# Masked attention in one kernel of eight layers: when three layer norms and twelve maxima of the next batch are issued

## The chip, the cores and the metric

The kernel runs on one core of a Trainium2 chip. The core has five engines with instruction queues of their own: TensorE (PE) for matrix products, VectorE (DVE) and GpSimd (POOL) for elementwise work, ScalarE (ACT) for functions such as the exponential, and SyncE (SP), which here only starts DMAs. They meet only through semaphores. The metric is the time of one execution on the device in microseconds (us), as the median of several runs.

## The reference

Four pairs of attention and feed-forward follow one another on x, of shape (4 batches, 512 positions, 128 features). Every one of the eight reads the layer norm of x and adds its result to x:

```python
def _layernorm(x, axis=-1, eps=1e-05):
    m = jnp.mean(x, axis=axis, keepdims=True)
    v = jnp.var(x, axis=axis, keepdims=True)
    return (x - m) / jnp.sqrt(v + eps)

x = x + _L1_xattn_ref(_layernorm(x, axis=-1), ctx_1024, ctx_1024, mask, ...)
x = x + _L1_ffn_ref(_layernorm(x, axis=-1), ...)

def _L1_xattn_ref(q, k, v, mask, Wq, bq, Wk, bk, Wv, bv, Wo, bo):   # 16 heads of 8
    qh, kh, vh = heads(q @ Wq.T + bq), heads(k @ Wk.T + bk), heads(v @ Wv.T + bv)
    logits = einsum('bhqd,bhkd->bhqk', qh, kh) / sqrt(8) + mask * -1e9
    weights = softmax(logits)                      # over the 77 keys
    return merge(einsum('bhqk,bhkd->bhqd', weights, vh)) @ Wo.T + bo
```

The mask has one row per query, the same for all batches and heads. The third attention (`_L2_xattn_ref`) has the same sizes and no mask.

## The kernel before

Batches are worked one after another inside each layer. The layers are numbered l = 0 to 3 for the attentions; the norm of layer i (0 to 7, attention and feed-forward counted together) and batch b is made by a chain over five steps on four engines:

- `dve_stats`: DVE computes mean and variance (L244, L249) of x of that batch;
- `pool_rstd`: POOL computes the reciprocal root (L273, L275);
- `dve_scale`: DVE subtracts and multiplies, in four instructions, into xn (L259);
- `pe_norm`: PE transposes xn into PSUM bank 7 (L292, four instructions);
- `act_norm`: ACT copies it out as float32 (xt, L310) and as bfloat16 (xh, L312), and `pool_low` on POOL subtracts the two (xl, L279).

xn, xt and the statistics have one buffer each, so the norms follow one another in one fixed order, and semaphores count them by a number `n`.

The masked attention (l = 1) and the unmasked one (l = 2) use the functions called dense. Keys of the 16 heads (16 x 77 = 1232) are cut into ten units t = 0 to 9 of 128 keys (the last has 80). A unit is: on PE, scores (six products of 512 columns for l = 1, L792 to L799; four for l = 2); on ACT, two exponentials (L979 to bfloat16, L982 to float32); on POOL, the difference of the two (tile P, L997); on PE, twelve small products with the values (L810 to L812). The scores run three units ahead of the values. So within unit t of the loop PE issues the scores of unit t + 3, then the values of unit t. Scores need the exponentials of three units earlier.

Between units other work is woven in, by the tables MAX_DENSE and MAX_LATE and by conditions on t, and each engine has its own loop with the same conditions: the row maxima of the next batch (twelve steps j = 0 to 11: products L699 to L703 on PE, a maximum L713 on DVE, through two PSUM banks), and norms. Behind the last maximum, DVE makes the shift in five short instructions (L1019 to L1027), PE transposes it (`pe_shift`, L942), ACT copies it (L1014), and only then can the next batch's scores start. At the end of a batch DVE divides by the sums (L911, L915), PE transposes the result (L818), ACT copies it (L860), PE projects it into bank 7 (L961), and DVE adds it to x (`residual`, L1069, L1071), inside the next batch.

Norms in the masked attention before: batch 0 makes the three norms of its own layer for batches 1, 2 and 3, at units 0, 2 and 4 (DVE), and the later steps up to unit 8; batches 1, 2 and 3 each make the norm of the following feed-forward for batch 0, 1 and 2, with PE's transposes after unit 6 and ACT's copies after unit 7. The maxima lie in units 4 to 8 in batch 0 and in units 0 to 6 in batches 1 and 2. Batch 3 has none.

## Time and profile before

The median of three runs is 1403.4 us (1402.85 to 1404.61). The profiled execution took 1402.44 us, and its span, from the first to the last recorded instruction, is 1400.7 us.

| engine | busy us | share of the span | instructions |
|---|---|---|---|
| PE | 1154.9 | 82% | 9714 |
| DVE | 859.0 | 61% | 2249 |
| ACT | 712.6 | 51% | 1438 |
| POOL | 638.9 | 46% | 642 |

The masked attention runs from 544.86 us (its first scores) to 674.40 us (the first transpose behind its last batch), the unmasked one from about 827 us to 934 us. No engine is busy all the time, so the time of a stage is read from the waits: a row of the timeline shows in square brackets how long the engine sat idle before the instruction and what released it.

### The profile page before, as it was taken

To read this page: it belongs to the slowest core of one execution; us is meant where nothing else is said; L and a number is where in the kernel's file an instruction comes from. 1 tells how busy PE (TensorE), PEld (TensorE's weight loads), DVE (VectorE), ACT (ScalarE), POOL (GpSimd) and SP (SyncE) were. 2 spreads that over 40 slices of the span, in tenths; PEclk is the share of its full clock that TensorE was granted. 3 is DMA by queue.
4 is the path that set the end of the run, shared out by engine and by line. 5 is a ranking of instruction groups with operands and counts; after the bars stand their busy time and mean duration, and the time that the engine had idled before them with its cause. 6 is when DMAs were issued, how large, how long until landed. Compare 5 with 4: busy or idle time off the path is not lost.

```text
span 1400.7 us, 25357 instructions
## 1 busy us (share of the span) xinstructions
PE 1154.9 (82%) x9714; PEld 745.8 (53%) x9714; DVE 859.0 (61%) x2249; ACT 712.6 (51%) x1438; POOL 638.9 (46%) x642
## 2 busy tenths in 40 slices
PE   4578989989978798888799978668887969888766
PEld 2235555655546564444466744345554537656666
DVE  3666667776448624444477755447788764554498
ACT  2256756666853302334354425446866745555355
POOL 2145556656753352435222225433554553553356
PEclk9599999999995558999799988879999978999898
DMA  5000000000010000000000000010000000000000
GB/s 180 0 2 26 14 13 14 14 26 14 26 32 20 20 0 1 1 1 1 14 1 1 1 0 1 1 31 1 1 1 1 1 1 1 1 1 2 1 9 25
DMA packets 6181, 17.60 MB, mean 13 GB/s; under 512 B 1837, under 2 KB 2435, under 8 KB 5725
## 3 DMA queue, kind: packets, MB, share of 16 engines
q1 hardware_dynamic: 6060, 15.98, 3.9%
q8 instruction: 78, 1.28, 0.4%
q14 instruction: 43, 0.34, 0.1%
HBM read 14.85 MB, written 1.05 MB: 11 GB/s over the span
## 4 chain that ended last, share of the span: by engine, by line
PE 58%; DVE 21%; POOL 10%; ACT 5%; issue 4%; SPq 1%; DMA 0%; POOLq 0%; DVEq 0%; ACTq 0%
POOL P L997 4%; DVE xn L259 4%; PE ps L961 3%; PE ps L1792 3%; DVE mx L713 3%; PE ps L1949 3%; PE ps L1938 2%; DVE mx L1155 2%; PE ps L1939 2%; PE ps L1940 2%; POOL rstd L275 2%; PE ps L1146 2%; PE ps L1217 2%; PE ps L1220 2%; PE ps L1218 2%
## 5 line engine op out<-in xcount | busy, mean ns | idle before, releaser
L997 POOL TENSOR_TENSOR P<-P 128x512 bf16<-128x512 f32 (+1 forms) x304 | 352.3, 1174 | 313.9 <-ACT P L982 312.3
L979 ACT ACTIVATE P<-ps 128x512 bf16<-128x512 f32 (+1 forms) x272 | 161.9, 595 | 104.3 <-PE ps L1220 31.2
L982 ACT ACTIVATE P<-ps 128x512 f32<-128x512 f32 (+1 forms) x272 | 161.6, 594 | 25.9 <-POOL P L997 25.8
L1155 DVE TENSOR_REDUCE mx<-ps 128x1 f32<-128x589 f32 x128 | 97.0, 768 | 78.2 <-PE ps L1149 76.6
L713 DVE TENSOR_REDUCE mx<-ps 128x6 f32<-128x462 f32 x144 | 79.7, 580 | 79.3 <-PE ps L703 42.0
L259 DVE TENSOR_SCALAR xn<-x,mv,rstd 128x128 f32<-128x128 f32 x128 | 71.6, 620 | 24.0 <-POOL rstd L275 23.8
L2148 POOL TENSOR_SCALAR work<-work 128x512 f32<-128x512 f32 x36 | 35.0, 973 | 96.0 <-DVE work L2106 96.0
L810 PE MATMUL ps<-V,P 128*128 128x27 bf16 (+2 forms) x320 | 33.1, 177 | 37.7 <-POOL P L997 37.7
L2186 PE MATMUL ps<-fh,xh 128*128 128x128 bf16 x256 | 49.6, 234 | 16.2 <-DVE x L2315 13.3
L1146 PE MATMUL ps<-work,xh 128*128 128x512 bf16 x128 | 51.8, 408 | 11.4 <-DVE mx L1155 10.4
L2029 ACT ACTIVATE work<-ps,cols 128x512 f32<-128x512 f32 x72 | 47.4, 688 | 21.5 <-PE ps L1940 21.0
L1938 PE MATMUL ps<-xh,fh 128*128 128x512 bf16 x144 | 56.6, 393 | 0.0
L1939 PE MATMUL ps<-xl,fh 128*128 128x512 bf16 x144 | 56.3, 391 | 0.0
L1940 PE MATMUL ps<-xh,fl 128*128 128x512 bf16 x144 | 55.5, 385 | 0.0
L1792 PE MATMUL ps<-pw,work 128*128 128x128 f32 x384 | 51.0, 278 | 5.1 <-DVE work L1888 5.1
L1847 ACT ACTIVATE work<-ps 128x512 f32<-128x512 f32 x48 | 28.3, 597 | 52.3 <-PE ps L1785 52.3
L810 PEld LDWEIGHTS ps<-V,P 128*128 128x128 bf16 (+1 forms) x320 | 27.5, 98 | 50.7 <-POOL P L997 45.2
L273 POOL TENSOR_TENSOR veps<-mv,epst 128x4 f32<-128x4 f32 x40 | 8.0, 201 | 101.1 <-DVE mv L249 101.1
L310 ACT ACTIVATE xt<-ps 128x512 f32<-128x512 f32 x24 | 14.4, 600 | 77.9 <-PE ps L292 77.9
L1792 PEld LDWEIGHTS ps<-pw,work 128*128 128x128 f32 x384 | 48.1, 191 | 9.9 <-DVE work L1888 6.1
L699 PE MATMUL ps<-Mh,xh 128*128 128x462 bf16 x144 | 46.5, 357 | 7.2 <-DVE mx L713 6.5
L1237 PE MATMUL ps<-V,P 128*128 128x65 bf16 (+1 forms) x384 | 45.0, 194 | 7.7 <-POOL P L997 7.6
(426 smaller groups left out, 3861.0 us busy)
## 6 DMA issues: line engine op xcount, KB each, us to landing
work<-in_fw SPq DMA_DIRECT2D x12, 418.0 KB, 3.2
pw<-in_pw SPq DMA_DIRECT2D x1, 3264.0 KB, 12.3
attn<-in_selB SPq DMA_DIRECT2D x4, 308.0 KB, 3.7
x<-in_x SPq DMA_DIRECT2D x1, 1024.0 KB, 4.8
attn<-in_g SPq DMA_DIRECT2D x1, 1024.0 KB
out_x<-x SPq DMA_DIRECT2D x4, 256.0 KB, 2.1
attn<-in_g SPq DMA_DIRECT2D x1, 512.0 KB
V<-in_ctxP SPq DMA_DIRECT2D x1, 462.0 KB, 4.9
```

What stands on the lines that cost most here:

```text
L259: last = nc.vector.tensor_scalar(xn[:, j, :], src[:, j, :], mv[:, j, 0:1], rstd[:, j:j + 1], ALU.subtract, ALU.mult)
L713: nc.vector.tensor_reduce(mx[:, q, h0:h0 + n], bank(j % 2, n * KC).rearrange("p (h k) -> p h k", h=n), AX, ALU.max).then_inc(s["mx"], 1)
L810: nc.tensor.matmul(o, ph, vh, start=t == 0 and q % 2 == 0, stop=False, skip_group_check=True)
L979: nc.scalar.activation(Ph[n % 3][0:rows, :], src, ACT.Exp, **kw)
L982: nc.scalar.activation(Pf[n % 2][0:rows, :], src, ACT.Exp, **kw).then_inc(s["ex"], 1)
L997: nc.gpsimd.tensor_tensor(Pl[n % 3][0:rows, :], Pf[n % 2][0:rows, :], Ph[n % 3][0:rows, :], ALU.subtract).then_inc(s["pl"], 1)
L1146: nc.tensor.matmul(bank(pair), xq, MX[:, h % 2, :], start=True, stop=True)
L1155: nc.vector.tensor_reduce(mx[:, q, h:h + 1], ps[:, p:p + 512 + KC], AX, ALU.max).then_inc(L[0]["mx"], 1)
L1792: last = nc.tensor.matmul(bank(5 + u % 2, 128, off=128 * q), hb[8 + u % 2][:, 128 * q:128 * q + 128], wdown(u), start=True, stop=True)
L1938: nc.tensor.matmul(o, wh, xh[:, b, :], start=True, stop=False)
L1939: nc.tensor.matmul(o, wh, xl[:, b, :], start=False, stop=False)
L1940: nc.tensor.matmul(o, wl, xh[:, b, :], start=False, stop=True).then_inc(s["h"], 1)
```

## The change

The norms of the masked attention for batches 1, 2 and 3 are no longer all made in batch 0. Each batch makes the next batch's norm in its first units (statistics at unit 0, scaling at unit 1, transposes at unit 2, ACT at unit 3, POOL's low part at unit 4). The norm of the following feed-forward moves one unit later (statistics 3, scaling 5, transposes 7, ACT 8, low part 9). The maxima of the masked attention lie in units 4 to 8 in every batch, and the transposes of the shift come behind the last unit in every batch. As norms of two layers now alternate, their number `n` comes from a list of the order. Where the early norm follows a residual (batches 1 to 3), PE also waits until the residual has read bank 7. The unmasked attention shares the functions: there the one norm of batch 0 has its reciprocal root on POOL after unit 0 and no longer after unit 1; all else stays.

```diff
+        NORM_ORDER = [(2, 0), (2, 1), (2, 2), (3, 0), (2, 3), (3, 1), (3, 2), (3, 3)]
+
+        def turn_of(i, b):
+            return 2 * B + NORM_ORDER.index((i, b)) if i in (2, 3) else B * i + b
...
+            if i == 2:
+                return ([norm_of(2, b + 1)] if b < B - 1 else []) + ([norm_of(3, b - 1)] if b else [])
             if b == 0:
-                return [norm_of(i, k) for k in range(1 if i == 2 else 3, B)]
+                return [norm_of(i, 3)]
...
+        def norm_slots(l, b):
+
+            m = norms(2 * l, b)
+            out_ = {}
+            for mm in m:
+                out_[0 if mm["i"] == 2 or b == 0 else 2 if l == 2 else 3] = mm
+            return out_
+
         def dense_steps(l, b, t):
 
-            return () if b == B - 1 else (MAX_LATE if l == 1 and b == 0 else MAX_DENSE).get(t, ())
+            return () if b == B - 1 else (MAX_LATE if l == 1 else MAX_DENSE).get(t, ())
...
-                    if t in (2, 4, 6) and t // 2 - 1 < len(m) and b == 0 or t == 6 and b:
-                        mm = m[t // 2 - 1 if b == 0 else 0]
-                        pe_norm(pe, mm)
-                    if t == (NT - 1 if l == 1 and b == 0 else NT - 2) and b < B - 1:
+                    for at in (2, 4):
+                        if t - at in m and (at == 2) == (t - at < 1):
+                            if at == 2 and b:
+                                pe.wait_ge(s["res"], b)
+                            pe_norm(pe, m[t - at])
+                    if t == (NT - 1 if l == 1 else NT - 2) and b < B - 1:
                         shift(b + 1)
...
-                    if t in (3, 5, 7) and (t - 3) // 2 < len(m) and b == 0 or t == 7 and b:
-                        act_norm(act, m[(t - 3) // 2 if b == 0 else 0])
+                    for at in (3, 5):
+                        if t - at in m and (at == 3) == (t - at < 1):
+                            act_norm(act, m[t - at])
...
+                    if t in m:
+                        dve_stats(dve, m[t])
+                    for at in (1, 2):
+                        if t - at in m and (at == 1) == (t - at < 1):
+                            dve_scale(dve, m[t - at])
                     if t == 1 and b:
                         residual(b - 1)
...
+                    for at in (0, 1):
+                        if t - at in m and (at == 0) == (t - at < 1):
+                            pool_rstd(pool, m[t - at])
+                    for at in (4, 6):
+                        if t - at in m and (at == 4) == (t - at < 1):
+                            pool_low(pool, m[t - at])
```

On ACT, at the end of batch 1 of the masked attention, the two copies of a norm (xt, xh) stand before the change between the exponentials (P) of unit 7 and those of unit 8:

```order
L979 ACTIVATE P<-ps 128x512
L982 ACTIVATE P<-ps 128x512
L310 ACTIVATE xt<-ps 128x512
L312 ACTIVATE xh<-xt 128x512
L979 ACTIVATE P<-ps 128x512
L982 ACTIVATE P<-ps 128x512
L979 ACTIVATE P<-ps 80x512
L982 ACTIVATE P<-ps 80x512
```

After the change the same end of the batch reads, from the exponentials of unit 8 on:

```order
L988 ACTIVATE P<-ps 128x512
L991 ACTIVATE P<-ps 128x512
L317 ACTIVATE xt<-ps 128x512
L319 ACTIVATE xh<-xt 128x512
L988 ACTIVATE P<-ps 80x512
L991 ACTIVATE P<-ps 80x512
L1023 ACTIVATE nmT<-ps 48x512
```

So the copies move behind unit 8, and only unit 9 (80 keys) stands behind them. The other norm's copies now stand behind unit 3.

On DVE, from the start of batch 1 of the masked attention: maxima (mx), the residual of batch 0 (L1069, L1071), and the norm of the feed-forward for batch 0, before the change:

```order
L713 TENSOR_REDUCE mx<-ps 128x6 x2
L1069 TENSOR_TENSOR x<-ps,x 128x512
L1071 TENSOR_TENSOR x<-x,rowc 128x512
L713 TENSOR_REDUCE mx<-ps 128x4
L713 TENSOR_REDUCE mx<-ps 128x6
L244 BN_STATS stats<-x 128x6 x4
L247 MEMSET tick 128x1
L249 BN_AGGR mv<-stats 128x2 x4
L713 TENSOR_REDUCE mx<-ps 128x6
```

And after it:

```order
L251 BN_STATS stats<-x 128x6 x4
L254 MEMSET tick 128x1
L256 BN_AGGR mv<-stats 128x2 x4
L266 TENSOR_SCALAR xn<-x,mv,rstd 128x128 x4
L1078 TENSOR_TENSOR x<-ps,x 128x512
L1080 TENSOR_TENSOR x<-x,rowc 128x512
L251 BN_STATS stats<-x 128x6 x4
L254 MEMSET tick 128x1
L256 BN_AGGR mv<-stats 128x2 x4
L728 TENSOR_REDUCE mx<-ps 128x6 x2
L728 TENSOR_REDUCE mx<-ps 128x4
```

The statistics and the scaling of the norm for batch 2 now stand ahead of the residual, and all maxima stand behind the statistics of the second norm.

On POOL, at the start of batch 0 of the unmasked attention, the reciprocal root (veps, rstd) stands before the change behind the differences P of units 0 and 1:

```order
L518 TENSOR_TENSOR V<-work,V 128x25x8
L997 TENSOR_TENSOR P<-P 128x512 x2
L273 TENSOR_TENSOR veps<-mv,epst 128x4
L275 TENSOR_TENSOR rstd<-veps,mhalf 128x4
L997 TENSOR_TENSOR P<-P 128x512 x3
L279 TENSOR_TENSOR xl<-xt,xh 128x512
```

After it:

```order
L525 TENSOR_TENSOR V<-work,V 128x25x8
L1006 TENSOR_TENSOR P<-P 128x512
L280 TENSOR_TENSOR veps<-mv,epst 128x4
L282 TENSOR_TENSOR rstd<-veps,mhalf 128x4
L1006 TENSOR_TENSOR P<-P 128x512 x4
L286 TENSOR_TENSOR xl<-xt,xh 128x512
```

The reciprocal root has moved ahead of the difference of unit 1; the low part xl stays behind unit 4.

## Rows read from the trace of the kernel before

**Rows 1.** The page: the chain that ended last, shares of the span by engine.
```profile
PE 58%; DVE 21%; POOL 10%; ACT 5%; issue 4%; SPq 1%; DMA 0%; POOLq 0%; DVEq 0%; ACTq 0%
```

**Rows 2.** Windows, batches 0, 1, 3: length, busy of PE, PEld, DVE, ACT, POOL, clock.
```profile
544.86:579.67 34.81, 29.23 (x244) 15.76 (x244) 19.42 (x51) 15.69 (x28) 18.25 (x19) 0.90 0.01 1
579.67:613.42 33.75, 29.10 (x248) 16.46 (x249) 11.82 (x33) 13.06 (x24) 13.67 (x13) 0.90 0.00 1
...
647.37:674.40 27.03, 20.41 (x203) 11.60 (x199) 10.60 (x23) 12.44 (x23) 14.68 (x15) 0.82 0.00 1
```

**Rows 3.** PE's longest wait in those four batches: us in total, times, longest.
```profile
PE ps L810 <- POOL P L997: 16.6, 10, 3.3
```

**Rows 4.** Chain of waits, end of batch 1: start, us, what.
```profile
607.35 0.61 ACT xt L310
...
609.65 1.15 POOL P L997
610.81 1.11 POOL xl L279
```

**Rows 5.** PE timeline, batch 1: start, us, line, tiles, [idle before <-releaser].
```profile
588.29 0.36 PE L699 MATMUL ps<-Mh,xh 128*128 128x462 bf16 x1
...
589.08 0.38 PE L792 MATMUL ps<-xh,Mh 128*128 128x512 bf16 x1
...
590.37 0.18 PE L810 MATMUL ps<-V,P 128*128 128x27 bf16 x1
...
590.68 0.36 PE L699 MATMUL ps<-Mh,xh 128*128 128x462 bf16 x1
...
593.08 0.29 PE L699 MATMUL ps<-Mh,xh 128*128 128x308 bf16 x1
...
606.71 0.60 PE L292 MATMUL ps<-identf,xn 128*128 128x128 f32 x4
...
610.86 0.20 PE L810 MATMUL ps<-V,P 128*128 128x18 bf16 x1 [3.26 <-POOL P L997]
```

**Rows 6.** PE timeline, batch 0.
```profile
555.80 0.66 PE L292 MATMUL ps<-identf,xn 128*128 128x128 f32 x4 [0.40 <-DVE xn L259]
...
558.78 0.39 PE L792 MATMUL ps<-xh,Mh 128*128 128x512 bf16 x1 [0.72 <-ACT P L982]
...
575.82 0.29 PE L699 MATMUL ps<-Mh,xh 128*128 128x308 bf16 x1
...
578.37 0.62 PE L942 MATMUL ps<-identb,nm 128*48 128x128 bf16 x4 [0.93 <-DVE nm L1027]
579.67 0.61 PE L792 MATMUL ps<-xh,Mh 128*128 128x512 bf16 x1 [0.68 <-ACT nmT L1014]
```

**Rows 7.** PE timeline, end of batch 3.
```profile
665.87 0.64 PE L292 MATMUL ps<-identf,xn 128*128 128x128 f32 x4
...
672.28 0.20 PE L810 MATMUL ps<-V,P 80*128 80x18 bf16 x1 [1.73 <-POOL P L997]
```

**Rows 8.** DVE timeline, the scaling of a norm in two places.
```profile
512.77 1.11 DVE L259 TENSOR_SCALAR xn<-x,mv,rstd 128x128 f32<-128x128 f32 x4 [5.17 <-POOL rstd L275]
...
661.12 4.51 DVE L259 TENSOR_SCALAR xn<-x,mv,rstd 128x128 f32<-128x128 f32 x4 [1.41 <-POOL rstd L275]
```

**Rows 9.** POOL timeline: masked, start of batch 1; unmasked, batch 0.
```profile
583.62 1.15 POOL L997 TENSOR_TENSOR P<-P 128x512 bf16<-128x512 f32 x1 [6.73 <-ACT P L982]
...
836.04 0.20 POOL L273 TENSOR_TENSOR veps<-mv,epst 128x4 f32<-128x4 f32 x1 [2.38 <-DVE mv L249]
```

**Rows 10.** PE timeline, batch 0 of the unmasked attention.
```profile
838.50 0.18 PE L810 MATMUL ps<-V,P 128*128 128x18 bf16 x1 [2.19 <-POOL P L997]
...
840.21 1.11 PE L292 MATMUL ps<-identf,xn 128*128 128x128 f32 x4 [0.87 <-DVE xn L259]
```

**Rows 11.** Windows at the start of batch 1, and in batch 0 of the unmasked one.
```profile
579.67:583.20 3.53, 3.52 (x9) 1.33 (x10) 0.09 (x1) 0.75 (x2) 0.00 (x0) 0.51 0.00 0
...
839.50:846.10 6.60, 5.89 (x40) 3.10 (x41) 2.61 (x7) 4.15 (x8) 2.49 (x4) 0.51 0.01 2
```

More of the change, by code:

```diff
@@ L212, in build @@
         SC = [0.125, 8 ** -0.5, 8 ** -0.5, 0.125]
+        NORM_ORDER = [(2, 0), (2, 1), (2, 2), (3, 0), (2, 3), (3, 1), (3, 2), (3, 3)]
+        def turn_of(i, b):
+            return 2 * B + NORM_ORDER.index((i, b)) if i in (2, 3) else B * i + b
         def norm_of(i, b, first=False):
-            return {"first": first, "n": B * i + b, "n2": (B if i == 6 else 0) + b, "b": b, "i": i, "double": i in (0, 6),
+            return {"first": first, "n": turn_of(i, b), "n2": (B if i == 6 else 0) + b, "b": b, "i": i, "double": i in (0, 6),
                     "gamma": {0: "gamma_lat", 6: "ln_gamma"}.get(i), "beta": {0: "beta_lat", 6: "ln_beta"}.get(i)}
@@ L240, in dve_stats @@
             else:
-                dve.wait_ge(done, m["n"] - B + 1)
+                dve.wait_ge(done, B * (m["i"] - 1) + m["b"] + 1)
             src = xn[:, :, :] if second else x[:, m["b"], :, :]
@@ L693, in pe_max @@
             if j == 0:
-                pe.wait_ge(N["xh"], s["first"] + b + 1)
+                pe.wait_ge(N["xh"], turn_of(2 * l, b) + 1)
             if j >= 2:
@@ L723, in pe_attn @@
             pe.wait_ge(Z["nmT"], s["zb"] + b + 1)
-            pe.wait_ge(N["xl"], s["first"] + b + 1)
+            pe.wait_ge(N["xl"], turn_of(2 * l, b) + 1)
             def scores(h):
@@ L786, in scores @@
                     pe.wait_ge(Z["nmT"], s["zb"] + b + 1)
-                    pe.wait_ge(N["xl"], s["first"] + b + 1)
+                    pe.wait_ge(N["xl"], turn_of(2 * l, b) + 1)
                 if n >= 3:
@@ L828, in pe_dense @@
             for b in range(B):
-                m = norms(2 * l, b)
+                m = norm_slots(l, b)
                 if b:
@@ L862, in act_dense @@
             for b in range(B):
-                m = norms(2 * l, b)
+                m = norm_slots(l, b)
                 for t in range(NT):
@@ L885, in dve_dense @@
             for b in range(B):
-                m = norms(2 * l, b)
+                m = norm_slots(l, b)
                 for t in range(NT):
@@ L889, in dve_dense @@
                         dve_max(dve, l, b + 1, j)
+                    if t in m:
[3 more added lines that the diff above has]
+                            dve_scale(dve, m[t - at])
                     if t == 1 and b:
                         residual(b - 1)
-                    if b == 0:
-                        if t in (0, 2, 4) and t // 2 < len(m):
-                            dve_stats(dve, m[t // 2])
-                        if t in (1, 3, 5) and t // 2 < len(m):
-                            dve_scale(dve, m[t // 2])
-                    else:
-                        if t == 2:
-                            dve_stats(dve, m[0])
-                        if t == 4:
-                            dve_scale(dve, m[0])
                 if b < B - 1:
@@ L922, in pool_dense @@
             for b in range(B):
-                m = norms(2 * l, b)
+                m = norm_slots(l, b)
                 for t in range(NT):
                     pool_parts(pool, s, 0, b * NT + t, SEGS[t][0])
-                    if b == 0:
-                        if t in (1, 3, 5) and (t - 1) // 2 < len(m):
-                            pool_rstd(pool, m[(t - 1) // 2])
-                        if t in (4, 6, 8) and (t - 4) // 2 < len(m):
-                            pool_low(pool, m[(t - 4) // 2])
-                    else:
-                        if t == 3:
-                            pool_rstd(pool, m[0])
-                        if t == 8:
-                            pool_low(pool, m[0])
+                    for at in (0, 1):
[4 more added lines that the diff above has]
+                            pool_low(pool, m[t - at])
         def pe_shift(pe, s, b):
@@ L1527, in pe_router @@
             E = EN[f]
-            pe.wait_ge(N["xl"], s["first"] + b + 1)
+            pe.wait_ge(N["xl"], turn_of(2 * f + 1, b) + 1)
             pe.wait_ge(N["xt"], turned[0])
```

## Prediction

> **What bounds the kernel now.** The page comes first. The chain that ended last lies on PE for 58% of the span, on DVE for 21% and on POOL for 10% [rows 1], so an edit on another engine counts only where PE waits for it. The change touches the masked attention and one place of the unmasked one, so the next view is the windows from the first scores of a batch to those of the next. Batches 0, 1 and 3 take 34.81, 33.75 and 27.03 us [rows 2], batch 2 33.95. Batches 0 and 1 have the same work of their own and the same maxima; batch 0 has two norms more. The waits of PE come third: in the four batches it waits 16.6 us in ten places for POOL's differences P, by far its longest wait [rows 3]. The chain of waits says where that comes from. At the end of batch 1, PE's transposes of the norm start at 606.71, ACT copies them (xt from 607.35, xh), and only then computes the exponentials of unit 8; POOL's difference starts at 609.65 and PE's values at 610.86, after 3.26 us idle [rows 4, 5]. ACT sits in its queue behind a norm that PE makes late, and the units behind it pay.
>
> Durations for the walk, all from batch 1 [rows 5]: a scores group of six products 589.08 to 590.37, 1.29 us; the twelve value products to 590.68, 0.31; a maximum step of 462 columns 588.29 to 589.08, 0.79. A step of 308 columns I take as 0.79 x 308 / 462 = 0.53. Twelve steps are 8 x 0.79 + 4 x 0.53 = 8.4 us, and they move, none goes. From the start of the norm's transposes to the values that stand behind ACT and POOL: 606.71 to 610.86, 4.15 us. From the transposes to the scores that wait for ACT, in batch 0: 555.80 to 558.78, 2.98 us [rows 6]. From the start of the last maximum step to the next batch's first scores (maximum, five DVE instructions, shift, copy): 575.82 to 579.67, 3.85; from the shift on, 1.30 [rows 6].
>
> **Batch 0.** Two of its three norms leave, with their transposes, their ACT copies and their scaling between the maxima. The remaining one comes 0.40 us earlier, since POOL's reciprocal root stands behind unit 0 and the wait for xn at 555.80 goes [rows 6]. Transposes at 555.40, scores of unit 7 at 558.38. Behind them on PE: unit 4 1.60, two steps 1.58, unit 5 1.60, three steps 2.11, unit 6 1.60, three steps 2.11, values 0.31, two steps 1.32, values 0.31, two steps 1.32. That ends at 572.24; the last step started at 571.71, and plus 3.85 the next batch starts at 575.56, against 579.67 [rows 6]. Gain 4.1 us. Late next is DVE's shift, which nothing covers. Bounds: 3.5 if the early 0.4 does not come and a maximum waits once, 4.8 if DVE is quicker without the other norms.
>
> **Batches 1 and 2.** Each gets one norm more at its start, 0.44 us of transposes, and has no maxima in units 0 to 3. Before, PE was through with the values of unit 2 at 593.08 [rows 5], two steps of 0.79 included. Without them the early transposes can start at 591.50. What they need: POOL's difference of unit 0 starts at 583.62 [rows 9] and takes 1.15; the root adds 1.25 (836.04 to 837.29 is its length), so DVE scales from 586.0, and at worst for 4.51 us [rows 8], to 590.5. The residual stands behind it on DVE (0.7 for the part that frees bank 7), 591.2. So the added wait on the residual is covered, by 0.3 us in that worst case and 3.7 us in the best (1.11 us of scaling). Queued behind the transposes are ACT's exponentials from unit 4, then scores of unit 7: 591.50 + 2.98 = 594.48. Unit 4 to 596.08, then as in batch 0: steps and units to the second norm's transposes, 10.63 us, at 606.71. That is the very time of before; then 4.15 more, values of unit 9 at 610.86, 0.31, and 1.30 from the shift: 612.47 against 613.42 (579.67 + 33.75). POOL has the second root and the low part ahead of unit 5, some 0.3 us late. Gain 0.7 a batch, 1.5 for both. The reason is that only unit 9 stands behind ACT's copies now, and that steps 10 and 11 run while PE would wait. Bounds: -0.3 to 1.3 each.
>
> **Batch 3.** No maxima. Before, two units stood behind ACT's copies, with POOL's low part (1.11, [rows 4]) between them: values of unit 9 at 672.28 [rows 7]. Now the transposes come one set of values later, 665.87 + 0.31 = 666.18, and unit 9 at 666.18 + 4.15 = 670.33. Gain 1.95; bounds 0.8 to 2.1.
>
> **The unmasked attention, batch 0.** This speaks against the change. POOL's root now stands ahead of the difference of unit 1. But its input, DVE's statistics, stands behind maximum 0, which PE issues only after the values of unit 0. POOL got the statistics at 836.04, after 2.38 us of waiting [rows 9], and this time cannot move. Before, that held up unit 2 (values at 838.50, 2.19 us idle, [rows 10]); now unit 1 gets its difference at that time, and unit 2 follows a unit later. PE: values of unit 1 at 838.50, 0.31, one step 0.2, scores of unit 5 0.87 (four products), values of unit 2 0.31, two steps 0.35: 840.5. DVE scales only after maximum 1, which PE now issues at 838.8 instead of before the wait: from 839.7, for 1.11 us alone to 4.51 beside POOL [rows 8]. POOL has about 1 us of differences left then, so I take 1.8, 841.5, and the transposes at 841.6 against 840.21 [rows 10]. Loss 1.4; bounds 0.3 and 3. The rest of the batch hangs on ACT's copies and shifts with them.
>
> On sharing, the trace shows the scaling at 1.11 us with POOL idle and 4.51 us beside four of POOL's operations [rows 8]. The Trainium skill (Advanced Engine Details and Errata, Mode Summary) says that the second SBUF port of VectorE is shared with GpSimd, so that such instructions block each other. By it all early scalings would be of the long kind, which the walk above still covers; the trace agrees with the rule.
>
> **Sum.** 4.1 + 1.5 + 1.95 - 1.4 = 6.15 us. The profiled execution took 1402.44 us, so 1396.3; the median of the runs is 0.96 us above that execution, so 1397.3, and I say 1397. SP's queue and all other stages keep their order.
>
> **Rivals.**
> (a) The clock holds at the seams. The first 3.53 us of batch 1 ran at a granted clock of 0.51, that is 1.2 GHz, after PE had sat idle twice before the shift and the scores [rows 6, 11]; this costs half, 1.75 us, at each of three seams. With less idle time ahead the clock could stay at 2.4 GHz: 3 x 1.75 = 5.2 more, 1392. Against it: the idle time ahead of the shift at seam 0 grows in my walk (572.55 to 574.26), since PE is through earlier.
> (b) The front stalls. If the scaling starts later than 586.0 or the residual is late, transposes, ACT and the following scores of batches 1 and 2 all move. Two us late in each undoes 1.5 and costs 2.5: 6.15 - 4 = 2.15, so 1401.3. For it: a cover of 0.3 us in the worst case. Against it: POOL has only one or two differences to run at that time.
> (c) Slower: the clock falls inside the batches. PE now waits twice in batches 1 and 2 (before the scores of unit 7, and before unit 9) and once more in batch 0 of the unmasked attention. There, after two waits [rows 10], the clock was 0.51 for 6.60 us [rows 11], which costs 3.3. One such stretch more in each of batches 0 to 2 costs 9.9 and gives 1397.3 + 9.9 = 1407. It makes the kernel slower by more than 0.2% from 8.95 us on, 18 us more at the low clock. Against it: in batch 0, waits of 0.40 and 0.72 us within 3 us [rows 6] left the window's clock at 0.90 [rows 2].
>
> The Trainium skill (TensorE: Matmul & The Clock Gate, A second HAM failure mode) says that frequent short idle times between groups of matmuls can make the clock swing and cost throughput. That would be (c); the rows of batch 0 do not bear it out, those of the unmasked batch do.
> (d) The gain does not come, because ACT's queue is not what PE waits for: within 0.2%. The chain of rows 4 speaks against it.
>
> **Numbers.** My walk 0.66, (a) 0.10, (b) 0.13, (c) 0.06, (d) 0.05. Within 0.2%, about what a measurement can tell from no change, means above 1400.6. Bounds of the terms: low end 3.5 - 0.6 + 0.8 - 3 = 0.7, high end 4.8 + 2.6 + 2.1 - 0.3 = 9.2; not all fall together, so the walk alone has 1394.5 to 1400, and with (a) and (b) the range is 1392.5 to 1401.3. Faster: 0.66 + 0.10 + a third of (b) = 0.81; same: the rest of (b), (d) = 0.13; slower 0.06.
>
> **What the profile after would show.** Batch 0 at some 30.7 us, batches 1 and 2 at some 33, batch 3 at 25.1; no wait of 3 us for POOL before unit 8, one of about 2 before unit 9; in the unmasked batch 0, PE's wait of some 3.5 us before the values of unit 1 and the transposes over 1 us later. I am wrong if the early transposes wait for xn or for the residual, if PEclk of the batches falls below 0.85, or if the loss in the unmasked attention is over 3 us.

## The result, and the profile after

The changed kernel takes 1389.94 us in the median of four runs (1387.0 to 1394.15); the kernel before took 1404.01 in four runs beside it (1402.85 to 1405.39). The ratio is 0.990, with a 95% interval of 0.988 to 0.992: 14 us less, where 6 were forecast, and just below the range. The repeat further down (e2) has it 12 us faster, with 1393.14 us, which lies within the range, so the gain is known as 12 to 14 us. Executions far off the others (one of 1687 us in e2, one of 2199 us of the kernel before) are left out of the ratios, here and below, but not out of the medians (e2 without it has 1392.62). The profiled execution of the changed kernel is the longest of its four, 1394.15 us with a span of 1392.4, 8.3 us shorter than the span before. So the stages are compared one by one.

The chain that ended last, from the page, is almost that of [rows 1]:

```profile
PE 58%; DVE 21%; POOL 10%; ACT 5%; issue 5%; SPq 1%; DMA 0%; POOLq 0%; another core or an unknown queue 0%; DVEq 0%; ACTq 0%
```

The windows of the four masked batches, first scores to first scores (the last to the transpose behind the batch), with the columns of [rows 2]. The record of the very first product is missing in the changed kernel, so each mark is some 0.2 us late, which cancels in the lengths of batches 0 to 2:

```profile
549.64:578.55 28.91, 25.52 (x234) 14.38 (x236) 13.06 (x26) 13.42 (x24) 13.59 (x13) 1.00 0.01 2
578.55:612.81 34.26, 28.96 (x250) 16.47 (x252) 19.00 (x50) 14.04 (x26) 15.92 (x16) 0.95 0.00 1
612.81:647.02 34.21, 28.91 (x249) 16.42 (x252) 18.82 (x49) 14.03 (x26) 15.94 (x16) 0.95 0.00 1
647.02:671.36 24.34, 19.50 (x193) 11.22 (x195) 8.25 (x19) 12.45 (x23) 14.71 (x15) 0.92 0.00 1
```

Against 34.81, 33.75, 33.95 and 27.03 before, that is -5.9, +0.5, +0.3 and -2.7. Batch 0 ran at full clock from end to end, and no batch at less than 0.92.

PE's waits in those batches (us in total, times, longest) answer to [rows 3]. POOL's P has gone from 16.6 us in ten places to 6.8 in three; what has grown is the wait for the shift (nm) and for its copy (nmT), at the seams. The two rows of the kernel before that answer to them come first:

```profile
PE ps L942 <- DVE nm L1027: 0.9, 1, 0.9
PE ps L792 <- ACT nmT L1014: 1.4, 2, 0.7
```

```profile
PE ps L825 <- POOL P L1006: 6.8, 3, 3.0
PE ps L808 <- ACT nmT L1023: 4.1, 4, 1.1
PE ps L951 <- DVE nm L1036: 4.0, 3, 1.5
PE ps L808 <- ACT P L991: 1.9, 2, 1.0
```

PE's timeline at the end of batch 1 answers to [rows 5], its last two rows to batch 0 of the unmasked attention and [rows 10]:

```profile
605.49 0.60 PE L299 MATMUL ps<-identf,xn 128*128 128x128 f32 x4
...
609.63 0.18 PE L825 MATMUL ps<-V,P 80*128 80x18 bf16 x1 [1.92 <-POOL P L1006]
...
611.32 0.40 PE L951 MATMUL ps<-identb,nm 128*48 128x128 bf16 x4 [1.23 <-DVE nm L1036]
612.81 0.63 PE L808 MATMUL ps<-xl,Mh 128*128 128x512 bf16 x1 [1.08 <-ACT nmT L1023]
...
834.23 0.20 PE L825 MATMUL ps<-V,P 128*128 128x27 bf16 x1 [3.54 <-POOL P L1006]
...
837.58 0.66 PE L299 MATMUL ps<-identf,xn 128*128 128x128 f32 x4
```

From the transposes to the values of unit 9 it is 4.14 us (4.15 forecast), with a wait of 1.92. But from those values to the next scores it is 3.18 us, where the walk had 0.31 + 1.30 = 1.61. DVE's and POOL's timelines show why:

```profile
608.28 0.20 DVE L1028 CAST nm<-mx 128x64 bf16<-128x64 f32 x1
608.51 1.21 DVE L1030 TENSOR_TENSOR mr<-mx,nm 128x64 f32<-128x64 f32 x1
609.75 1.03 DVE L1032 CAST nm<-mr 128x64 bf16<-128x64 f32 x1
610.81 0.22 DVE L1034 TENSOR_TENSOR mr<-mr,nm 128x64 f32<-128x64 f32 x1
611.07 0.20 DVE L1036 CAST nm<-mr 128x64 bf16<-128x64 f32 x1
```

```profile
608.43 1.15 POOL L1006 TENSOR_TENSOR P<-P 80x512 bf16<-80x512 f32 x1 [7.47 <-ACT P L991]
609.54 1.19 POOL L286 TENSOR_TENSOR xl<-xt,xh 128x512 bf16<-128x512 f32 x1
```

The five small instructions of the shift take 0.2 us each alone. L1030 runs beside POOL's last difference and takes 1.21, L1032 beside its low part and takes 1.03: each ends within 0.15 us of the POOL operation beside it.

The span, stage by stage, between the same ACT instructions of both kernels (us). These stages are near those of the windows above, but with ACT's shift copies and aT as marks, for they are recorded in every kernel below:

| stage | before | after | difference |
|---|---|---|---|
| from the first mark to the masked attention (code unchanged) | 529.16 | 533.92 | +4.76 |
| masked attention | 131.95 | 124.36 | -7.59 |
| its feed-forward (unchanged) | 150.90 | 150.25 | -0.65 |
| unmasked attention | 108.64 | 110.43 | +1.79 |
| its feed-forward, two parts (unchanged) | 191.73 | 190.04 | -1.69 |
| last attention (unchanged) | 185.91 | 181.13 | -4.78 |
| the rest (unchanged) | 73.08 | 73.16 | +0.08 |

The two changed stages give -5.8, against 6.15 forecast, but e3 and e4 below show that the +1.79 of the unmasked attention also comes where its code is that of the kernel before. So only the masked attention's 7.6 us are the work of the edits, and the stages behind it give 5.3 more on balance. The +4.8 ahead of it belongs to this execution, as the experiments show. In the last attention no instruction differs; the windows of its three batches, first before, then after, show a longer first and third batch before the change, at a lower granted clock:

```profile
1138.29:1186.14 47.85, 41.18 (x372) 29.71 (x372) 22.30 (x73) 25.41 (x45) 21.59 (x21) 0.84 0.01 2
1186.14:1229.67 43.53, 37.43 (x372) 28.32 (x372) 22.97 (x65) 23.50 (x43) 20.28 (x19) 0.92 0.00 1
1229.67:1274.94 45.27, 39.16 (x372) 28.97 (x372) 22.98 (x65) 23.62 (x43) 20.44 (x19) 0.89 0.00 1
```

```profile
1133.90:1178.74 44.84, 38.24 (x372) 27.14 (x372) 21.54 (x73) 25.05 (x45) 21.57 (x21) 0.92 0.01 2
1178.74:1222.65 43.91, 37.82 (x372) 28.17 (x372) 22.98 (x65) 23.48 (x43) 20.35 (x19) 0.92 0.00 1
1222.65:1266.59 43.94, 37.84 (x372) 28.09 (x372) 22.96 (x65) 23.58 (x43) 20.40 (x19) 0.92 0.00 1
```

### The profile page after: what moved, and what is told of

The parts are those of the page before. It is cut to its first block, busy times and chain, and to the rows that moved or that the text cites. A ratio compares the mean times of both kernels' runs of the same rounds, so it can differ in the third digit from the quotient of the medians.

```text
span 1392.4 us, 25240 instructions
## 1 busy us (share of the span) xinstructions
PE 1138.7 (82%) x9597; PEld 740.5 (53%) x9714; DVE 860.3 (62%) x2249; ACT 711.7 (51%) x1438; POOL 638.8 (46%) x642
## 3 DMA queue, kind: packets, MB, share of 16 engines
HBM read 14.85 MB, written 1.05 MB: 11 GB/s over the span
## 4 chain that ended last, share of the span: by engine, by line
PE 58%; DVE 21%; POOL 10%; ACT 5%; issue 5%; SPq 1%; DMA 0%; POOLq 0%; another core or an unknown queue 0%; DVEq 0%; ACTq 0%
POOL P L1006 4%; DVE xn L266 3%; PE ps L970 3%; DVE mx L728 3%; PE ps L1801 3%; PE ps L1958 2%; PE ps L1948 2%; PE ps L1949 2%; DVE mx L1164 2%; PE ps L1947 2%; PE ps L1227 2%; PE ps L1155 2%; POOL rstd L282 2%; PE ps L1229 2%; PE ps L1228 2%
## 5 line engine op out<-in xcount | busy, mean ns | idle before, releaser
L1947 PE MATMUL ps<-xh,fh 128*128 128x512 bf16 x133 | 52.2, 393 | 0.1
L286 POOL TENSOR_TENSOR xl<-xt,xh 128x512 bf16<-128x512 f32 x32 | 37.2, 1164 | 28.5 <-ACT xh L319 28.5
## 6 DMA issues: line engine op xcount, KB each, us to landing
pw<-in_pw SPq DMA_DIRECT2D x1, 3264.0 KB, 12.4
```

The lines of the kernel that those rows point to most:

```text
L1947: nc.tensor.matmul(o, wh, xh[:, b, :], start=True, stop=False)
```

## The experiments

Each kernel is compared with the kernel before on the same chip. The first table has the runs. The second has the profiled executions: the masked batches, then the sums of the masked, the unmasked and the last attention's three batches, from ACT's shift copies. "Low" is the time of the masked attention at 1.2 GHz, worked out as 2 x length x (1 - granted clock). It is not time lost: such a stretch costs half of its length only where PE is busy in it.

| kernel | median us | ratio to before | 95% interval |
|---|---|---|---|
| e1_before_again | 1402.27 | 1.0000 | 0.9985 to 1.0015 |
| e2_after_again | 1393.14 | 0.9916 | 0.9897 to 0.9935 |
| e3_root_after_unit1 | 1392.20 | 0.9924 | 0.9905 to 0.9943 |
| e4_norm_one_later | 1392.12 | 0.9923 | 0.9902 to 0.9944 |
| e5_before_delay | 1400.56 | 0.9978 | 0.9964 to 0.9992 |
| e6_after_delay | 1391.58 | 0.9913 | 0.9889 to 0.9937 |
| e7_low_next_batch | 1391.52 | 0.9898 | 0.9869 to 0.9926 |
| e8_ff_norm_not_later | 1398.72 | 0.9951 | 0.9932 to 0.9970 |
| e9_copies_behind_shift | 1382.02 | 0.9849 | 0.9830 to 0.9868 |
| e10_both_attentions | 1380.23 | 0.9821 | 0.9803 to 0.9839 |
| e11_old_norms_copies_late | 1386.48 | 0.9873 | 0.9854 to 0.9893 |
| e12_maxima_late | 1400.52 | 0.9978 | 0.9966 to 0.9990 |

| kernel | masked batches 0, 1, 2, 3 | masked | low | unmasked | last |
|---|---|---|---|---|---|
| before | 34.82, 32.91, 33.95, 29.66 | 131.34 | 31.7 | 108.64 | 136.65 |
| after | 28.78, 34.21, 34.22, 26.53 | 123.74 | 12.4 | 110.43 | 132.69 |
| e2 | 28.77, 34.22, 34.23, 26.56 | 123.78 | 12.4 | 110.47 | 132.71 |
| e4 | 34.06, 31.12, 31.45, 27.29 | 123.92 | 19.9 | 110.26 | 132.96 |
| e7 | 28.77, 33.25, 33.56, 27.24 | 122.82 | 19.8 | 110.95 | 132.72 |
| e8 | 28.78, 35.95, 36.00, 28.38 | 129.11 | 25.9 | 111.29 | 132.69 |
| e9 | 28.77, 31.97, 30.48, 23.03 | 114.25 | 6.9 | 110.09 | 132.71 |
| e10 | 28.77, 31.94, 30.46, 23.05 | 114.22 | 6.9 | 104.05 | 136.60 |
| e11 | 33.83, 31.01, 28.39, 24.73 | 117.96 | 16.6 | 104.18 | 136.69 |
| e12 | 34.76, 32.89, 33.51, 27.59 | 128.75 | 28.5 | 111.10 | 132.67 |

**Both kernels once more (e1, e2).** No edit. The question was whether the gain in unchanged stages comes back.

> The kernel before, run again. Theory A (the part of the gain beyond some 7 us is chance of single runs: the clock of TensorE falls at different places from run to run): 1404 in the median, but a spread of several us as the changed kernel showed (1387 to 1394), and a profile whose unchanged stages differ from the first profile by some us. Theory B (the unchanged stages really run faster behind the change): 1403 to 1405 with every run within 1.5 us, and a profile like the first.

> The changed kernel, run again. Theory A: the median moves up, to some 1394 to 1398, as the direct gain of the two dense attentions is about 7 us. Theory B: the median stays at 1388 to 1391. In both, the masked attention's four batches take 121.5 to 122 us in its profile (129.5 before) and the unmasked attention is some 2 us slower than before.

Both came back stage for stage: e1 has 131.39, 108.66 and 136.69 us in the three attentions, e2 the row of the changed kernel within 0.05 us. As far as two executions of each can tell, the gain in unchanged stages belongs to the kernel and not to one execution. The medians fell between the two theories (1393.14, where they had 1394 to 1398 and 1388 to 1391), and the runs of the kernel before spread over 6.4 us, not 1.5. What did not come back is the time ahead of the masked attention: over the marks of the table of stages 528.0 us in e2 against 533.9, most of it in the first stage, 91.5 against 97.5 us with 27.4 and 37.0 us at the low clock. So the code ahead, the same in all kernels, accounts for 6 us between two executions of one kernel. That it makes most of the 7 us that the changed kernel's runs lie apart is likely, but only two of them have a profile.

**The unmasked attention's root put back (e3).** Tells what the forecast loss of 1.4 us costs.

```diff
-                        if t - at in m and (at == 0) == (t - at < 1):
+                        if t - at in m and (at == 0) == (t - at < 1 and l == 1):
                             pool_rstd(pool, m[t - at])
```

> The changed kernel with POOL's reciprocal root in batch 0 of the unmasked attention put back behind the difference of unit 1. My reading (the early root holds up unit 1): batch 0 of that attention 1.0 to 2.5 us shorter than in the changed kernel, its wait before the values of unit 1 gone and one of 2.2 us before unit 2 back; the whole 1 to 2.5 us faster. Rival (the maximum on DVE is what sets that batch, wherever the root stands): no difference over 0.4 us.

Batch 0 of the unmasked attention took 25.61 us instead of 26.55, batch 1 then 26.73 instead of 25.80, and the sum is 110.42 against 110.43. The loss is real in its batch (0.94 us), and the next batch swallows it, so nothing of it reaches the end, and the runs are no faster (0.9924). With the root back this stage has the code of the kernel before, and still takes 110.42 us where that took 108.64. So the 1.79 us of the table of stages are not the root's.

**One edit alone (e4).** Of the whole change only the feed-forward norm of masked batches 1 to 3 goes one unit later, in the kernel before. All three norms stay in batch 0, and maxima as they were.

```diff
-                    if t in (2, 4, 6) and t // 2 - 1 < len(m) and b == 0 or t == 6 and b:
+                    if t in (2, 4, 6) and t // 2 - 1 < len(m) and b == 0 or t == (7 if l == 1 else 6) and b:
```
(and so for ACT, 8 instead of 7; DVE, 3 and 5; POOL, 4 and 9)

> The kernel before, with only the feed-forward norm in batches 1 to 3 of the masked attention one unit later on each engine. ACT's queue theory: only unit 9 stands behind ACT's copies then; values of unit 9 start 1.9 us earlier in each of the three batches, 5.7 us in the masked attention. Rival (maxima and the shift set the end of the batch): under 1 us in batches 1 and 2, 1.9 in batch 3. If the unchanged stages gain in proportion (theory B), the whole is over 8 us faster; if they do not (A), 5 to 6.

Its ratio, 0.9923, is that of the whole change. Its masked attention gains 7.4 us, more than the 5.7 expected, and its unmasked attention, whose code is that of the kernel before, takes 1.6 us more, as in the changed kernel. The windows of its masked batches:

```profile
544.60:578.66 34.06, 27.97 (x241) 15.79 (x244) 19.41 (x57) 15.72 (x29) 18.23 (x19) 0.93 0.01 1
578.66:609.78 31.12, 28.45 (x232) 16.13 (x236) 12.80 (x35) 13.04 (x24) 11.45 (x11) 0.91 0.00 1
609.78:641.23 31.45, 28.21 (x244) 16.24 (x248) 13.57 (x36) 13.03 (x25) 13.71 (x13) 0.95 0.00 1
641.23:668.52 27.29, 20.80 (x209) 12.32 (x212) 9.71 (x23) 13.03 (x26) 16.97 (x17) 0.89 0.00 1
```

By the same marks batches 1 to 3 are 1.8, 2.5 and 2.4 us shorter than before, the first of them at the same clock (0.91): one unit instead of two stands behind ACT's copies. Compared with the whole change batches 1 and 2 are 3 us shorter, and batch 0 is 5 longer; the other parts of the change shift time between batches and add nothing to the sum (123.92 against 123.74). The edit moves all five steps of the norm, POOL's low part too, so it does not part ACT's copies from the rest of the chain; what names them is the order of events in [rows 4].

How much of this is waiting and how much is clock? The windows of the whole masked attention, of the kernel before (e1), the changed kernel and e4, have nearly the same number of records of PE's products:

```profile
543.66:675.66 132.00, 107.54 (x926) 61.08 (x940) 55.54 (x149) 55.48 (x101) 60.25 (x60) 0.88 0.00 1
548.77:673.13 124.36, 104.01 (x928) 59.31 (x940) 59.72 (x149) 55.40 (x102) 60.15 (x60) 0.95 0.00 1
544.60:669.13 124.53, 105.44 (x926) 60.48 (x940) 55.48 (x149) 55.41 (x101) 60.37 (x60) 0.92 0.00 1
```

PE does the same products in all three. Its busy time falls by 3.5 us with the change and by 2.1 in e4, at a higher clock, and its idle time by 4.1 and 5.4. So nearly half of the changed kernel's gain there is clock, and in e4 most is waiting.

**A pure delay (e5, e6).** ACT gets eight small copies ahead of the unmasked attention; their result isn't used. Tells whether a shift in time alone, with no other edit, changes the length of unchanged code.

```diff
+            if l == 2:
+                act.wait_ge(Z["nmt"], s["zb"] + 1)
+                for k in range(8):
+                    nc.scalar.activation(aT[0:ROWS, 1, 64 * k:64 * k + 64], bank(0, 256).bitcast(BF16)[0:ROWS, 0:64], ACT.Copy)
             act_shift(act, s, 0)
```

> The kernel before with eight small extra copies on ACT (48 x 64 elements, into an unused tile) ahead of the first shift copy of the unmasked attention: a pure delay of 1 to 1.7 us on the path, no other change. Theory P (the unchanged stages change length with the moment at which they are reached, because the stretches at 1.2 GHz fall elsewhere): stages behind the delay that are unchanged move by over 1 us each way in their length, and the whole differs from before by something other than the delay, anywhere from -6 to +5 us. Rival Q (a delay is only a delay): the whole 1 to 1.7 us slower, every later stage of the same length within 0.3 us.

> The changed kernel with the same eight copies at the same place. Theory P: the 5 us that the changed kernel gained in unchanged stages (unmasked attention to the last attention) come out otherwise, by over 1.5 us. Rival Q: 1 to 1.7 us slower than the changed kernel, each later stage of the same length within 0.3 us.

ACT's timeline of e5 shows the delay, 0.84 us from the first copy to the shift's, and the windows what the last attention, 300 us later, made of it:

```profile
829.44 0.96 ACT L864 ACTIVATE aT<-ps 48x64 f32<-48x64 bf16 x8 [11.75 <-PE ps L946]
830.28 0.60 ACT L1018 ACTIVATE nmT<-ps 48x512 bf16<-48x512 bf16 x1
```

```profile
1145.04:1191.53 46.49, 39.72 (x372) 28.69 (x372) 21.30 (x70) 25.04 (x45) 21.50 (x21) 0.89 0.01 2
1191.53:1233.68 42.15, 36.04 (x372) 26.93 (x372) 22.98 (x65) 23.48 (x44) 20.27 (x19) 0.96 0.00 1
1233.68:1277.59 43.91, 37.80 (x372) 28.17 (x372) 22.99 (x65) 23.58 (x44) 20.41 (x19) 0.92 0.01 1
```

The three batches took 132.55 us instead of 136.65, with the masked attention as slow as ever (131.9). But the profile of e5 differs from those of the kernel before already ahead of the delay (92.30 us instead of 90.99 in the stage from 206.98 to 299.28 us), so the 4.1 us cannot be put down to the delay. The clean pair is e6 and e2, the changed kernel with and without it: the four stages up to the end of the masked attention take 92.4, 145.7, 101.0 and 124.4 us in both. Behind it the unmasked attention took 113.01 us instead of 110.47, and the batches of the last attention 46.51, 42.19 and 43.92 instead of 44.83, 43.91 and 43.97: the same code, cut up in another way, with the same sum. So a delay of 0.85 us does move unchanged code by 1.7 us in a batch 300 us later (rival Q falls), but no run shows that it can bring the 4 us of the last attention.

Nor is it the time since the start of the kernel. e2 reaches the masked attention 5.8 us earlier than the changed kernel's first profile and has every later stage of it within 0.1 us. e12 and the kernel before reach the last attention's stage at 1127.44 and 1127.43 us, and its three batches take 132.7 and 136.65. The delay in e5 cost more elsewhere (2.2 us in the unmasked attention), and the profiled execution of e5, 1405.01 us, the longest of ten, shows no gain as a whole. Its median does, by 0.22%, where rival Q had it 1 to 1.7 us slower. Which stages gain in the other nine is not seen.

**POOL's low part out of the shift's way (e7).** In batches 1 and 2 the low part of the last norm moves behind unit 1 of the next batch.

```diff
+                    if l == 1 and b and t == 1 and late:
+                        pool_low(pool, late.pop())
...
+                            if l == 1 and at == 6 and b < B - 1:
+                                late.append(m[t - at])
+                            else:
+                                pool_low(pool, m[t - at])
```

> The changed kernel with POOL's low part (xl) of the feed-forward norm of batches 1 and 2 moved out of unit 9 into unit 1 of the next batch. Port theory (DVE's shift between batches is stretched from 1.2 to 2.9 us because POOL's difference and low part run beside it): the shift's five instructions take some 1.9 us, batches 1 and 2 are 1.0 us shorter each, 2 us in the masked attention. Rival (the shift waits for something else, as the last maximum): no change of the shift, under 0.3 us in the batches.

DVE's and POOL's timelines, end of batch 1:

```profile
606.60 1.15 DVE L1036 TENSOR_TENSOR mr<-mx,nm 128x64 f32<-128x64 f32 x1
607.78 0.20 DVE L1038 CAST nm<-mr 128x64 bf16<-128x64 f32 x1
608.01 0.23 DVE L1040 TENSOR_TENSOR mr<-mr,nm 128x64 f32<-128x64 f32 x1
```

```profile
606.52 1.15 POOL L1012 TENSOR_TENSOR P<-P 80x512 bf16<-80x512 f32 x1 [7.47 <-ACT P L997]
```

The instruction beside the difference still takes 1.15 us, the one that stood beside the low part is back to 0.20. Batches 1 and 2 gained 0.96 and 0.66 us, batch 3 lost 0.7, which leaves 0.9 in all where 2 were expected; in the runs it is no different from the changed kernel. The Trainium skill (Advanced Engine Details and Errata, Mode Summary) says that VectorE's second SBUF port is shared with GpSimd, so that GpSimd's instructions and VectorE's two-port ones block each other. The trace agrees for the cast: 0.20 us beside an idle POOL, 1.03 beside the low part.

**The changed kernel without e4's edit (e8), and late maxima without early norms (e12).** These part the change the other way. In e8 only the slot is edited; e12 is e4 with the maxima in units 4 to 8 and the shift behind unit 9 in every batch.

```diff
-                out_[0 if mm["i"] == 2 or b == 0 else 2 if l == 2 else 3] = mm
+                out_[0 if mm["i"] == 2 or b == 0 else 2] = mm
```

```diff
-            return () if b == B - 1 else (MAX_LATE if l == 1 and b == 0 else MAX_DENSE).get(t, ())
+            return () if b == B - 1 else (MAX_LATE if l == 1 else MAX_DENSE).get(t, ())
```

> The changed kernel with the feed-forward norm of the masked attention's batches 1 to 3 put back one unit (statistics at 2, transposes behind unit 6, ACT behind unit 7); the early norms and the late maxima stay. ACT's queue theory (the one-unit move is what pays): unit 8 waits behind ACT's copies again, batches 1 and 2 some 0.5 to 1.5 us longer than in the changed kernel, batch 3 1.9 us longer, 3 to 5 us in the masked attention. Rival (the moved norms and maxima pay): under 1.5 us in all.

> The kernel before with the feed-forward norm one unit later (as in the run that did only that, batches 1 and 2 there 31.1 and 31.5 us) and, new, the maxima of batches 1 and 2 in units 4 to 8 and the shift's transposes behind the last unit; the three norms stay in batch 0. Theory M (the late maxima are what costs in batches 1 and 2, since the shift then stands alone at the end, beside POOL): batches 1 and 2 at 33 to 34 us each, within 1 us of the changed kernel's 34.2. Rival E (the early norm costs: its transposes and the wait of the scores of unit 7): batches 1 and 2 at 31.5 to 32.5.

e8 keeps the short batch 0, but batches 1 and 2 take 36 us and batch 3 28.4: without the slot the masked attention gains 2.2 us instead of 7.6 (a difference of 5.4, where 3 to 5 were expected), and the runs 0.5% instead of 0.8 to 1.0. The time at 1.2 GHz moves along (25.9 us in e8, 12.4 with the slot), so the slot's worth includes clock. e12 against e4: late maxima cost 1.8 and 2.1 us in batches 1 and 2, and 4.8 in all four. In batch 1 the clock was the same (0.91 and 0.92), in batch 2 lower (0.91 against 0.95), so part of the 2.1 can be clock. By the order, the last step now stands a unit nearer to the shift, which has that much less to hide behind; this reason is argued, the cost is measured. The early norm adds the rest, 1.3 and 0.7 us (e12 to the changed kernel); at 32.9 and 33.5 us e12 lies between theory M and rival E. But the norms' move takes 6.0 us out of batch 0 and 1.1 out of batch 3, 5.0 in all. So the slot is the gain, late maxima in batches 1 and 2 a loss of 4.8, and the norms' move pays for them and no more.

**All of ACT's norm copies behind the shift's copy (e9), in both attentions (e10), and without early norms (e11).** If ACT's queue is the cause, the feed-forward norm should stand behind no unit at all.

```diff
-                    for at in (2, 4):
+                    for at in (2, LATE_PE(l, b)):
...
-                        if t - at in m and (at == 3) == (t - at < 1):
+                        if t - at in m and (at == 3) == (t - at < 1) and not (at == 5 and LATE(l, b)):
                             act_norm(act, m[t - at])
                 if b < B - 1:
                     act_shift(act, s, b + 1)
+                if LATE(l, b):
+                    act_norm(act, m[2 if l == 2 else 3])
```

LATE holds for masked batches 1 to 3 in e9, and in e10 also for unmasked batches 1 and 2; POOL's low part goes to the next batch as in e7. e10 also has e3's edit. e11 is the same in the kernel before.

> The changed kernel, but in the masked attention's batches 1 to 3 the feed-forward norm's transposes behind unit 8 and ACT's two copies behind all ten exponentials and the shift copy; its low part on POOL in unit 1 of the next batch. No exponential waits for a norm then. ACT's queue theory: the wait before the values of unit 9 goes and the shift is not stretched, batches 1 and 2 1.5 to 2.2 us shorter than in the changed kernel, batch 3 2 to 3 us. Rival (the late maxima and the shift set the end anyway): batches 1 and 2 at most 1 us shorter.

> The changed kernel with ACT's copies behind the shift copy in both dense attentions (batches 1 to 3 of the masked, 1 and 2 of the unmasked), low parts in the next batch, and POOL's root of the unmasked batch 0 back behind unit 1. Masked attention 5 to 7 us shorter than in the changed kernel, unmasked 4 to 6; the whole 1380 to 1386. Rival (late maxima set the end of the masked batches): masked only 2 to 3 us shorter, the whole 1384 to 1389.

> The kernel before (three norms in batch 0, maxima early in batches 1 and 2) with the feed-forward norm's transposes behind unit 8, ACT's copies behind the shift copy and the low part in the next batch, in batches 1 to 3 of the masked and 1 and 2 of the unmasked attention. With the shift covered by the last units and no exponential behind a norm, batches 1 and 2 of the masked attention at 29 to 30.5 us (34.2 in the changed kernel), batch 3 some 24; unmasked batches 1 and 2 some 3 us shorter each. The whole 1382 to 1388. Rival: something else holds the units at the end, as the pace of POOL's differences; batches over 31 us, the whole not under 1390.

PE's waits in e9, from 545 to 672 us (the masked attention, its first shift and the code behind it), and then the first four us of its batches 1, 2 and 3:

```profile
PE ps L965 <- DVE nm L1050: 5.5, 4, 1.9
PE ps L813 <- ACT nmT L1037: 2.7, 4, 0.7
PE ps L813 <- ACT P L1005: 2.2, 3, 0.7
...
PE ps L831 <- POOL P L1020: 1.2, 2, 0.7
```

```profile
574.43:578.43 4.00, 3.35 (x8) 1.19 (x9) 2.07 (x12) 1.17 (x3) 0.00 (x0) 0.59 0.00 0
606.40:610.40 4.00, 3.35 (x16) 1.57 (x17) 2.08 (x12) 3.33 (x7) 0.68 (x1) 1.00 0.01 4
636.88:640.88 4.00, 3.35 (x16) 1.57 (x17) 0.92 (x3) 3.33 (x7) 0.69 (x1) 1.00 0.02 4
```

The wait for POOL's P has gone from 6.8 us to 1.2, and the masked attention takes 114.25 us, 9.5 less than with the change. Batches 1 to 3 gained 2.2, 3.7 and 3.5 us, more than the 1.5 to 2.2 and 2 to 3 expected. The windows show a part that was not in the theory: batches 2 and 3 start at 2.4 GHz, with 16 products in four us, and batch 1 does not, with 8. Batch 1 takes 31.97 us and batch 2 30.48. e9 runs in 1382.02 us. e10 takes 6.0 us more out of the unmasked attention (104.05), but unchanged stages behind take them back: from there to the last attention's start +1.4, and from its start to the end of its last batch 185.8 us instead of 181.1. The profiled executions of e9 and e10 are 0.5 us apart and the medians 1.8. e10's, 1380.23 us, is 1.8% below the kernel before and the shortest of all; the changed kernel is 0.8 to 1.0% below it. e11 shows that the early norms are worth having once the copies are out of the way: its masked attention takes 3.7 us more, batch 0 alone 5. Its batches 1 and 2, with the maxima early, are 3.0 us shorter together. Early norms with early maxima were not run.

## Why the prediction was wrong, and where it was right

**The step that failed is the last sentence of the sum, "SP's queue and all other stages keep their order", by which they added nothing.** Order they kept, length they did not. The stages whose code is the same gave 0.65 + 1.69 + 4.78 - 0.08 = 7.0 us, in e2 up to the last attention as well. The unmasked attention took 1.79 back, and e3 and e4 show that its edit has no part in that: with the code of the kernel before it takes 110.42 and 110.26 us, against 110.43 with the edit. So outside the masked attention 5.3 us came that the sum had at nothing, and the masked attention gave 7.6. e6 shows that a delay alone changes the length of unchanged code; why the change makes these stages shorter, and by what rule the stretches at 1.2 GHz fall, stays open. The rest of the 12 to 14 us between the medians is within what executions of one kernel differ by.

**Where the sum came near by luck.** The masked attention's three terms add up to 7.55 us, and 7.6 were measured by the marks on ACT. But the terms were 4.1, 1.5 and 1.95, and the batches gave 5.9, -0.8 and 2.7 (by the windows of first scores), and the walk had waits and no clock where 3.5 of the 7.6 us are clock.

**Mechanism: right.** ACT's queue behind a late norm is what PE waited for. The wait before unit 8 is gone, 4.14 us lie between transposes and unit 9, and e4 and e8 move 7.4 and 5.4 us of the masked attention by that one slot, e9 9.5 more by taking the copies out of the way. Rival (d) falls. So does (b): PE's waits have none for xn or for the residual in the masked attention, as DVE began the early scaling at 584.52 and took 2.80 us.

**Batch 0, 4.1 us: 5.9.** The first 14 us show it. From the first scores to those of unit 7 it was 558.78 - 544.86 = 13.92 us, and is 561.22 - 549.64 + 0.2 = 11.8, 2.1 less where 0.4 were forecast. The windows of four us at the start of the batch, before and after, read

```profile
545.00:549.00 4.00, 4.00 (x12) 1.47 (x11) 0.00 (x0) 2.19 (x3) 0.88 (x1) 0.57 0.00 0
```

```profile
550.00:554.00 4.00, 4.00 (x21) 1.78 (x19) 0.00 (x0) 3.31 (x6) 1.84 (x3) 1.00 0.00 0
```

A clock of 0.57 means that 3.4 of the 4 us ran at 1.2 GHz, which costs half, 1.7 us; now all ran at 2.4 GHz. 2.1 less 1.7 is the forecast 0.4, and 5.9 less 1.7 is 4.2, near the 4.1 of the walk. This clock was neither in the sum nor in rival (a), which had counted only the seams behind a batch. It is also not clearly the work of the change. e4, e5 and e11 have batch 0 as the kernel before has it, ran its first four us at 1.00 too, and took 34.06, 33.93 and 33.83 us by ACT's marks, against 34.82; only the two profiles of the kernel before and e12 start it low. So 0.8 to 1.0 us of the batch's gain goes with how the code ahead ran, and some 5 are left to the change.

**Batches 1 and 2, -0.7 each: +0.5 and +0.3.** The sign was wrong. To the values of unit 9 it is 609.63 - 578.55 = 31.08 us, the walk's 31.19. The term that was mis-sized is "from the shift on, 1.30", with 0.31 for the values: 3.18 us measured where the walk had 1.61. The walk took DVE's five instructions as done by then. Unstretched, 1.2 us from 608.28 on, they would be, for the values of unit 9 start at 609.63. It was read in batch 0 of [rows 6], where POOL was idle during the shift. In the new order unit 9's difference and the low part run beside it, two DVE instructions of 0.2 us take 1.21 and 1.03, the shift ends at 611.27, and e7 takes the second away again. The prediction used the shared port for the scaling [rows 8] and not for the shift.

**Batch 3, -1.95: -2.7,** its values of unit 9 coming 0.5 us earlier after its start than the walk had them (669.27 - 647.02 + 0.2 = 22.45, against 670.33 - 647.37 = 22.96). Its clock was 0.92 against 0.82.

**The unmasked batch 0, 1.4.** It was as forecast: a wait of 3.54 us (3.5) and the transposes late. The changed kernel is 3.68 us ahead at that place (POOL's first difference at 827.12 against 830.80), so 837.58 answers to 841.26 in the time of the kernel before: 1.05 us behind the 840.21 of [rows 10], 1.4 forecast. But e3 shows that the batch behind it gives this back. So the loss of 1.4 was right in its place and did not belong in the sum. The clock rose there (0.51 in the 6.60 us of [rows 11], 0.95 from 837.0 to 843.6 us after), and the batch was longer all the same.

**The clock.** Rival (a) was the nearest, with 1392, but its reason fell in part: batch 1's first 3.53 us ran at 0.56 instead of 0.51 [rows 11], not at 1.00. In e9 two of the three batches behind a seam did start at 1.00. The time at 1.2 GHz in the masked attention went from 31.7 to 12.4 us, because stretches at the start and end of batch 0 and ahead of the seams went. Rival (c) did not come. (The chances that the prediction adds up for faster make 0.80, not 0.81.) The Trainium skill (TensorE: Matmul & The Clock Gate, A second HAM failure mode) warns that frequent short idle times make the clock swing and cost throughput. By that rule the waits in batches 1 and 2, four each instead of three and 5.3 us instead of 4.6, could have cost clock; the trace does not bear it out, for the clock rose from 0.90 to 0.95. (It rose in the whole masked attention too, but there PE idles less, 20.4 us instead of 24.5.)

## What to carry to other kernels

Look at each in-order queue for work of one chain that stands ahead of another chain's next step: moving one norm's copies by one unit, and then behind the shift, was worth more than moving norms and maxima between batches. When a step is moved, price the short instructions of the critical seam with what will then run beside them on POOL, not with what runs there now. And where unchanged stages swing by several us when an earlier one changes its length, a forecast from changed stages needs a range at least that wide, and a variant is judged by its own stages as well as by the total.

## What the hardware showed that was not expected

Identical code takes one of a few lengths, each repeated to 0.2 us from kernel to kernel: the three batches of the last attention 136.6 or 132.7 us (132.96 in e4), the second part of the feed-forward ahead of it 87.3 or 84.2, with 8.7 or 6.7 us of it at 1.2 GHz. The first stage, which no kernel changes, took anything between 90.0 (e6) and 97.5 us. Over the whole span the low clock held some 325 us before and 295 after (286 in e2). A stage shortened by 6 us, as in e10, can thus give them back in stages that were not touched. And two of the shift's DVE instructions of 0.2 us, beside a POOL operation of 1.2 us that had begun just before, took until the end of that whole operation, so that their price was that of the neighbour and not their own.
